# Attention that sums z1 before the matrix product, with residual and bias in one block and gate rows from SBUF

**Profile.** One profiled execution on the slowest core, in us unless ns is written; L12 is line 12 of the kernel. 1 busy time (PEld: TensorE's weight loads), 2 busy tenths in 40 slices (PEclk: granted clock), 3 DMA queues, 4 the chain that ended last, 5 costly groups with the idle time before them and its releaser, 6 DMA issues.

```text
span 156.9 us, 2446 instructions
## 1 busy us (share of the span) xinstructions
PE 134.3 (86%) x795; PEld 76.2 (49%) x795; DVE 101.8 (65%) x378; ACT 62.0 (40%) x132; POOL 41.7 (27%) x53
## 2 busy tenths in 40 slices
PE   0998894799999999999979699999899898899720
PEld 0985562588767562473912366572345222322320
DVE  3987566647989889969654978957967114620342
ACT  2114353043533226656326065442762625651500
POOL 4877785001620002220000400001930700000370
PEclk9999999699999999999999999999999999999975
DMA  4577847950000156000046600026620046600011
GB/s 104 119 221 219 233 146 198 312 215 4 0 0 0 58 170 183 5 2 0 13 138 206 191 0 0 8 59 200 205 78 0 8 130 206 215 22 0 0 59 46
DMA packets 7904, 15.58 MB, mean 99 GB/s; under 512 B 1732, under 2 KB 2500, under 8 KB 7876
## 3 DMA queue, kind: packets, MB, share of 16 engines
q1 hardware_dynamic: 6416, 10.51, 21.5%
q0 software_dynamic: 1280, 4.72, 10.4%
q10 hardware_dynamic: 196, 0.21, 0.5%
HBM read 14.77 MB, written 0.66 MB: 98 GB/s over the span
## 4 chain that ended last, share of the span: by engine, by line
PE 43%; DMA 18%; issue 17%; POOL 12%; DVE 5%; ACT 2%; SPq 1%; DVEq 0%; POOLq 0%
PE bank L638 10%; PE bank L650 8%; DMA win<-gate_rows 8%; POOL win L264 8%; PE bank L567 5%; DMA win<-in_emb,window_at 5%; PE bank L600 5%; DMA gate_rows<-gates_t 3%; POOL ln_rstd L271 3%; PE bank L549 2%; PE bank L643 2%; DVE gated L1019 2%; PE bank L616 2%; DMA out<-y_out 1%; PE bank L657 1%
## 5 line engine op out<-in xcount | busy, mean ns | idle before, releaser
L416 ACT ACTIVATE hidden<-bank 128x512 f32<-128x512 f32 x64 | 34.3, 600 | 33.8 <-PE bank L638 29.1
L638 PE MATMUL bank<-gated,w_sb 64*128 64x512 f32 x128 | 34.8, 626 | 3.8 <-DVE gated L1019 2.7
L271 POOL TENSOR_TENSOR ln_rstd<-ln_var,minus_half 128x4 f32<-128x4 f32 x12 | 13.5, 1123 | 90.9 <-DVE ln_var L918 90.9
L1019 DVE TENSOR_TENSOR gated<-win,z_t 128x512 f32<-128x512 f32 x30 | 20.5, 700 | 15.0 <-DMA win<-gate_rows 14.9
L650 PE MATMUL bank<-hidden,ffn_raw 128*64 128x512 f32 x128 | 29.7, 600 | 0.0
L638 PEld LDWEIGHTS bank<-gated,w_sb 64*128 64x128 f32 x128 | 11.8, 185 | 17.8 <-DVE gated L1019 10.5
L264 POOL DMA_INDIRECT win<-in_emb,window_at x16 | 16.8, 1051 | 5.7 <-issue 4.5
L650 PEld LDWEIGHTS bank<-hidden,ffn_raw 128*64 128x64 f32 x128 | 8.3, 136 | 19.0 <-issue 13.0
L600 PEld LDWEIGHTS bank<-hv,probs 128*128 128x128 f32 x128 | 14.6, 192 | 1.4 <-issue 1.4
L600 PE MATMUL bank<-hv,probs 128*128 128x65 f32 x128 | 15.0, 275 | 0.2
L549 PE MATMUL bank<-ident,win 128*128 128x128 f32 x64 | 10.4, 289 | 4.7 <-DMA win<-in_emb,window_at 4.6
(11 more groups left out here) (121 smaller groups left out, 176.6 us busy)
## 6 DMA issues: line engine op xcount, KB each, us to landing
win<-gate_rows SPq DMA_DIRECT2D x60, 128.0 KB, 3.0
ffn_raw<-in_ffn_cols SPq DMA_DIRECT2D x1, 544.0 KB, 10.9
last_sb<-in_last_rows SPq DMA_DIRECT2D x2, 260.0 KB, 6.7
w_sb<-in_w SPq DMA_DIRECT2D x1, 512.0 KB, 9.9
out<-y_out SPq DMA_DIRECT2D x4, 128.0 KB, 2.0
win<-in_emb,window_at POOLq DMA_INDIRECT x16, 4.0
turned_raw<-in_turned_small ACTq DMA_DIRECT2D x1, 176.5 KB, 3.5
conv_w<-in_conv_chunks SPq DMA_DIRECT2D x1, 160.0 KB, 2.8
```

The lines of the kernel that those rows point to most:

```text
L271: pool.tensor_tensor(t["rstd"][:, :], t["var"][:, :], minus_half[:, :], ALU.pow).then_inc(rstd_made[n], 1)
L416: act.activation(hidden[:, 2 * (n % HIDDEN_PAIRS) + a, :], up_banks[2 * (n % 2) + a][:, :], ACT.Relu).then_inc(hidden_made, 1)
L638: nc.tensor.matmul(up_banks[2 * (n % 2) + a][:, :], w1_sb[half, pair, :], gated[half, pair, :], start=True, stop=True).then_inc(up_ps, 1)
L1019: nc.vector.tensor_tensor(gated[:, pair, :], gate_rows_now, z2_t[b % 2][:, :], ALU.mult).then_inc(gated_made, 1)
```

**Starting point.**

| What | Value |
|---|---|
| Time, median of 3 runs | 158.99 us (158.42 to 161.02) |
| The profiled execution's own time | 158.73 us |
| Its span in the profile | 156.9 us |
| TensorE (PE) matmuls busy | 134.3 us, 86% |
| VectorE (DVE) busy | 101.8 us, 65% |
| ScalarE (ACT) busy | 62.0 us, 40% |
| GpSimd (POOL) busy | 41.7 us, 27% |
| Gate rows, DMA to win | 60 issues of 128 KB, 3.0 us to landing |
| VectorE idle ahead of the gated product, ended by that DMA | 14.9 us |
| TensorE idle ahead of the first expert product, ended by VectorE's gated product | 2.7 us |
| TensorE idle ahead of the windows' transposes, ended by the gathers | 4.6 us |

**Reference program.**

```python
def attention(inp, W, a):                       # inp = layernorm(h0), called z1 below
    h = inp @ W
    f1, f2 = h @ a1, h @ a2
    e = leaky_relu(f1[:, :, None] + f2[:, None, :], 0.01)
    return elu(softmax(e, axis=-1) @ h)

def ffn(x, gate_w, gate_b, w1, b1, w2, b2, gamma, beta):      # x = layernorm(h1), called z2
    topk_vals, topk_idx = top_k(x @ gate_w + gate_b, 2)
    topk_w = softmax(topk_vals)
    h = relu(einsum('bsh,ehf->bsef', x, w1) + b1)
    expert_out = einsum('bsef,efh->bseh', h, w2) + b2
    moe = sum(topk_w[..., None] * take(expert_out, topk_idx))
    return layernorm(x + moe) * gamma + beta

h0 = conv(emb[clip(ids + offsets)])
h1 = h0 + attention(layernorm(h0), W, a)
out = h1 + ffn(layernorm(h1), ...)
```

**Change tried.** The order of the attention's products changes. z1, not h, is scaled by the exponential (into `zv`, with the exponential in the place of the last of the 64 columns, since z1's columns add up to zero) and is the stationary operand; the probabilities move. Even key tiles add up in the upper and odd ones in the lower half of the bank, ScalarE copies the sums to SBUF, and one product per query tile with `att_w` (W without its last row, that row taken off the others, and a column that picks the denominator; both halves stacked) gives attention and denominator. The projection makes only the f2 column.

The residual and the second bias join one 128-row block, `first_w`: z2 is copied by GpSimd beside the gates, is turned with them, and one product with half the columns goes to each half of `down_bank`. The DRAM tensor is gone: each gate pair is spread from two partitions of `gates_t` by one DMA. All five instruction lists are reordered, among them the gathers (batch by batch), the weight loads (held until gather (3, 1) has landed rather than (2, 3)), and `rotate_weights`, now in two halves.

```diff
@@ SyncE
-            sp.wait_ge(gathered[2][TILES - 1], 16)
+            sp.wait_ge(gathered[3][1], 16)
...
             def load_gates(b):
                 sp.wait_ge(gates_t_made, b + 1)
-                sp.dma_start(gate_rows[b], gates_t[b % 2][0:E, :]).then_inc(gate_rows_out, 16)
-                sp.wait_ge(gate_rows_out, 16 * (b + 1))
                 for pair in range(SPREAD if b == 0 else 0, PAIRS):
                     if b > 0:
                         sp.wait_ge(gated_made, (b - 1) * PAIRS + pair + 1)
-                    for a in range(2):
-                        sp.dma_start(gate_bc[pair][a * H:(a + 1) * H, :], gate_rows[b, 2 * pair + a:2 * pair + a + 1, :].to_broadcast([H, SEQ])
-                                     ).then_inc(gate_in[pair], 16)
+                    rows = gates_t[b % 2][2 * pair:2 * pair + 2, :].unsqueeze(1).to_broadcast([2, H, SEQ])
+                    sp.dma_start(gate_bc[pair], rows).then_inc(gate_in[pair], 16)
@@ GpSimd
+            def keep_z2(b):
+                pool.wait_ge(z2_made, b + 1)
...
+                pool.tensor_copy(gates[:, :, H:2 * H], z2[b % 2][:, :, 0, :]).then_inc(z2_kept, 1)
@@ ScalarE
+            def copy_sums(b):
+                act.wait_ge(sums_ps, b + 1)
+                act.activation(sums_t[:, :], bank_b[:, :], ACT.Copy).then_inc(sums_made, 1)
@@ TensorE, project
                 for q in range(TILES):
-                    last = nc.tensor.matmul(small_nh(b)[:, q, :], z[0:H, q * PARTS:(q + 1) * PARTS], wh, start=True, stop=True)
-                last.then_inc(h_ps, 1)
+                    last = nc.tensor.matmul(f2_cols(b)[:, q:q + 1], z[0:H, q * PARTS:(q + 1) * PARTS], wf[0:H, 1, 0:1], start=True, stop=True)
+                last.then_inc(f2_cols_ps, 1)
@@ TensorE, attend
-                    for i in range(TILES):
-                        last = nc.tensor.matmul(att_ps[:, i, :], probs[:, j, i * PARTS:(i + 1) * PARTS], hv[b % 2][:, j, :],
-                                                start=(i == 0 and j == 0), stop=(i == TILES - 1 and j == TILES - 1),
-                                                skip_group_check=True)
+                    a = j % 2
+                    last = nc.tensor.matmul(bank_b[a * H:(a + 1) * H, :], zv[b % 2][:, j, :], probs[:, j, :], start=(j < 2), stop=(j >= 2))
+                last.then_inc(sums_ps, 1)
+
+            def weigh_sums(b):
+                pe.wait_ge(sums_made, b + 1)
+                for q in range(TILES):
+                    last = nc.tensor.matmul(att_ps[:, q, :], sums_t[:, q * PARTS:(q + 1) * PARTS], att_w[:, :], start=True, stop=True)
+                last.then_inc(att_done, 1)
@@ TensorE, turn_gates
                 pe.wait_ge(gates_made, b + 1)
+                pe.wait_ge(z2_kept, b + 1)
@@ TensorE, the first block of the second product
-            def begin_down(b):
-                if b > 0:
-                    pe.wait_ge(moe_made, b)
-                nc.tensor.matmul(down_bank[0:H, :], unfold[:, :], z2_t[b % 2][0:H, :], start=True, stop=False)
-                nc.tensor.matmul(down_bank[H:2 * H, :], b2_rows[H:2 * H, :], gates_t[b % 2][H:2 * H, :], start=True, stop=False)
+            def add_first_rows(b):
+                for a in range(2):
+                    now = slice(a * SEQ // 2, (a + 1) * SEQ // 2)
+                    nc.tensor.matmul(down_bank[a * H:(a + 1) * H, now], first_w, gates_t[b % 2][:, now], start=False, stop=False)
```

More of the change, by code:

```diff
@@ L5, with tower @@
 PARTS = 128
-def tower(nc, ids, id_row, emb, conv_chunks, turned_small, gate_att, rows_bc, w1, last_rows, ffn_cols, out):
+def tower(nc, ids, id_row, emb, conv_chunks, turned_small, gate_rows, att_rows, rows_bc, w1, last_rows, ffn_cols, out):
     f32, i32, u32 = mybir.dt.float32, mybir.dt.int32, mybir.dt.uint32
@@ L89, in tower @@
         exp_r = sb("exp_r", [PARTS, TILES])
-        hv = [sb(f"hv{n}", [PARTS, TILES, H + 1]) for n in range(2)]
+        zv = [sb(f"zv{n}", [PARTS, TILES, H]) for n in range(2)]
+        sums_t = sb("sums_t", [PARTS, SEQ])
         probs = sb("probs", [PARTS, TILES, SEQ])
@@ L163, in gates_loaded @@
             return b + (1 if pair >= SPREAD else 0)
-        ids_in, rows_in, edge_in, conv_in, turned_in, gate_wh_in, bc_in, w1_in, last_in, ffn_in = [
-            sem(n) for n in ("ids_in", "rows_in", "edge_in", "conv_in", "turned_in", "gate_wh_in", "bc_in", "w1_in",
+        ids_in, rows_in, edge_in, conv_in, turned_in, gate_w_in, bc_in, w1_in, last_in, ffn_in = [
+            sem(n) for n in ("ids_in", "rows_in", "edge_in", "conv_in", "turned_in", "gate_w_in", "bc_in", "w1_in",
                              "last_in", "ffn_in")]
@@ L182, in tower @@
         centred_made = [sem(f"centred_made{n}") for n in range(3)]
-        z1_made, z1_t_ps, z1_t_made, f2_ps, f1_ps, h_ps = [
-            sem(n) for n in ("z1_made", "z1_t_ps", "z1_t_made", "f2_ps", "f1_ps", "h_ps")]
+        z1_made, z1_t_ps, z1_t_made, f2_ps, f1_ps, f2_cols_ps = [
+            sem(n) for n in ("z1_made", "z1_t_ps", "z1_t_made", "f2_ps", "f1_ps", "f2_cols_ps")]
         f2_read, s_min_made, s_max_made, f2_diff_made, exp_a_made, exp_b_made, exp_r_made, exp_v_made = [
@@ L314, in _ @@
             gather(1, 2)
+            gather(1, 3)
             gather(2, 0)
-            gather(1, 3)
             gather(2, 1)
+            gather(2, 2)
             gather(2, 3)
+            gather(3, 0)
             gather(3, 1)
@@ L439, in _ @@
             copy_windows(2, 3)
-            save_h0(1)
+            exps(0)
             copy_windows(3, 0)
-            exp_negative_part(0)
[L443 to L447, removed]
+            copy_convolution(2)
+            copy_sums(0)
+            save_h0(2)
+            copy_windows(3, 2)
+            copy_last_rows(3)
+            copy_windows(3, 3)
+            exp_negative_part(0)
+            copy_z1(1)
+            exps(1)
             copy_z2(0)
-            copy_z1(1)
             exp_gap(0)
             copy_convolution(3)
+            copy_sums(1)
+            copy_gates(0)
             save_h0(3)
-            copy_gates(0)
-            exps(1)
+            exp_negative_part(1)
+            copy_z1(2)
             hide(0, 0)
-            exp_negative_part(1)
             hide(0, 1)
+            copy_z2(1)
             hide(0, 2)
-            copy_z1(2)
             hide(0, 3)
-            copy_z2(1)
+            exp_gap(1)
             hide(0, 4)
             hide(0, 5)
-            exp_gap(1)
-            hide(0, 6)
             exps(2)
             copy_gates(1)
+            copy_sums(2)
+            hide(0, 6)
+            exp_negative_part(2)
             hide(0, 7)
-            exp_negative_part(2)
+            copy_z1(3)
+            hide(1, 0)
             empty_down(0)
-            hide(1, 0)
-            copy_z1(3)
             hide(1, 1)
@@ L475, in _ @@
             hide(1, 2)
+            exp_gap(2)
             hide(1, 3)
+            exps(3)
             hide(1, 4)
-            exp_gap(2)
-            exps(3)
+            hide(1, 5)
             copy_gates(2)
-            hide(1, 5)
+            copy_sums(3)
             hide(1, 6)
+            exp_negative_part(3)
             hide(1, 7)
-            exp_negative_part(3)
+            empty_down(1)
             hide(2, 0)
@@ L615, in gate @@
                 for q in range(TILES):
-                    last = nc.tensor.matmul(logits_psum[:, q, :], z2_t[b % 2][0:H, q * PARTS:(q + 1) * PARTS], gate_w, start=True, stop=True)
+                    last = nc.tensor.matmul(logits_psum[:, q, :], z2_t[b % 2][0:H, q * PARTS:(q + 1) * PARTS], gate_w[:, :], start=True, stop=True)
                 last.then_inc(logits_ps, 1)
@@ L627, in spread_gates @@
                 for a in range(SPREAD):
-                    half = slice(a * H, (a + 1) * H)
-                    nc.tensor.matmul(spread_banks[a][:, :], spread[half, a, :], gates_t[0][half, :], start=True, stop=True).then_inc(spread_ps, 1)
+                    rows = slice(a * QUARTER, (a + 1) * QUARTER)
+                    nc.tensor.matmul(spread_banks[a][:, :], spread[rows, a, :], gates_t[0][rows, :], start=True, stop=True).then_inc(spread_ps, 1)
             def up(b, pair):
@@ L633, in up @@
                 pe.wait_ge(gated_made, n + 1)
+                if b == 0 and pair % (PAIRS // 2) == 0:
+                    pe.wait_ge(w1_made, 2 * (pair // (PAIRS // 2) + 1))
                 if n > 1:
@@ L648, in down @@
                 pe.wait_ge(hidden_made, 2 * n + 2)
+                if b > 0 and pair == 0:
+                    pe.wait_ge(moe_made, b)
                 for a in range(2):
                     last = nc.tensor.matmul(down_bank[a * H:(a + 1) * H, :], w2_sb[:, 2 * pair + a, :], hidden[:, 2 * (n % HIDDEN_PAIRS) + a, :],
-                                            start=False, stop=(pair == PAIRS - 1))
+                                            start=(pair == 0), stop=(pair == PAIRS - 1))
                 last.then_inc(down_ps, 1)
@@ L678, in _ @@
             weigh_scores()
```

(190 more changed lines are left out.)

159 lines of the change are left out of this document (79 added, 80 removed).

**Outcome.** New time over old: 2.355, so slower.

The changed kernel takes 373.01 us (median of 4 runs, 371.70 to 373.76), the kernel before 160.0 us beside it: a ratio of 2.355, with a 95% interval of 2.340 to 2.370. The ratio compares fast runs alone, without slow ones of the kernel before such as 166.57 us, and so is a little more than 373.01 over 160.0. It is slower by 213 us, far outside the forecast of 149 to 158.

The account below looks back on a forecast made before the run. The prediction took TensorE to set the pace from the first products onward. From 159.0 us it took 6, 1.5 and 0.5 us of savings and added 2.5 us of new waits: 153.5 us, between 149 and 158.

Parts of the forecast that it names:

- the one on the gate rows: Gate rows in the expert stage: losing the 3.23 us trip through DRAM, mostly hidden, was counted as 1.5 us saved.
- a slow broadcast out of two SBUF partitions: Gate rows: broadcast slower than from DRAM, every expert product waits, kernel near 164 us; chance 0.11 for any slower result.
- the shorter attention and first block: TensorE products: weighted sum, projection, residual and bias together 6 us less over four batches.
- weighted sum: Attention on TensorE: 32 passes of 3.52 us a batch become four wide and four small products, 2.70 us.
- Sums and matrix product: New weighted sum of one batch: four 512-column products, then four small ones, 2.70 us together.
- The first block: Residual and bias, 0.57 and 0.42 us on the chain: two products of half the columns take 0.5 us less.
- The one-column products: Projection's four small products shrink from 65 columns to one, weight loads stay: 0.15 us counted a batch.
- the gathers' order: Start of the kernel: holding weight loads longer may bring the last gathered windows forward by under 1 us.

**Why the prediction was wrong.**

**What made the kernel slow.** The gate rows' DMA runs into two limits, one behind the other. (The gate rows are the rows of gates that are spread over 64 partitions each; every expert product waits for its own.) Its source begins with a dimension of 2, and so two DMA engines carry it: with that form alone, still from DRAM, the kernel before went from 158.76 to 259.39 us at 51 GB/s. And both source rows lie behind the same door of SBUF, a way out that a group of partitions shares, which gave about 27 GB/s to two engines: with the change's DMA alone the kernel before took 394.7 us. The gate rows are 30 transfers of 256 KB, 7.9 MB; at 26 to 28 GB/s they need 281 to 302 us, and from the first issue at 52.9 us to the last gated product at 353.1 us the kernel after takes 300 us, at 27 GB/s. That is what made it long. In the kernel before the same stage, 52.4 to 133.4 us, takes 81 us. With the DRAM route put back, and all the rest of the change kept, the kernel took 149.65 us.

**The door sets the time here, the engines would set the next one.** With two DMAs for each pair of experts, each from one partition, 14 instead of 2 engines were busy (a DMA share of 0.88 against 0.12), and the kernel still took 329.32 us. With one DMA a pair, but its two rows 17 partitions apart, it took 242.33 us, at 49 GB/s (one row of each pair holds zeros then, the bytes are the same); with 33 apart, 376.95 us. The Trainium skill's page "SBUF — State Buffer", section "Door 1: The DMA port swizzle", states that four neighbouring partitions and the four 32 further share one of 16 ports, and puts a port at 27.2 GB/s. These runs agree, at 24 to 28 GB/s with the rows on neighbouring partitions or 33 apart; the kernel with two DMAs a pair came to 32 GB/s, somewhat over that figure, but only by its bursts when the source moves from four rows to the next four: between them it ran at 28 GB/s. Its page "DMA: Bandwidth & Descriptors", section "Rules for kernel authors", says that an outermost dimension of c below 16 confines a DMA to at most c engines. The traces agree, with shares of 0.11 to 0.14 of 16, 1.8 to 2.2 engines, in which the other DMAs of the same stretches are counted too.

**The prediction's step that failed** is the one on the gate rows: "The gate rows lose their trip through DRAM ... so I count 1.5 us". It priced the store that goes away and took over the spreading transfer at its old speed. That transfer moves 256 KB a pair, eight times the 32 KB of a batch's store, and both its source and its form had changed: 27 GB/s where 180 to 200 had been. The prediction did name a slow broadcast out of two SBUF partitions as the way to lose, and put it at 164 us. That rival was right in its mechanism, and its size was off by a factor of some 40: a loss of 5 us against 213. The record gives no working for the 164. A bound was at hand: the kernel before spread 7.9 MB at 180 to 200 GB/s, 40 us of transfers in an 81 us stage; the transfer can be slower by a factor of two before it sets the pace, and at a seventh of the rate it needs some 290 us.

**The products: right in direction, over-estimated.** The forecast was 6 us less of TensorE work from the shorter attention and first block. With the DRAM route put back, TensorE's busy time went from 134.3 to 130.7 us, 3.6 us. The changed products themselves account for 3.1 us over four batches: weighted sum 15.0 to 13.6 us (9.2 for the sums, 4.4 for the product with the matrix), projection 4.0 to 3.8, first block 4.3 to 2.8. Sums and matrix product take 1.89 + 1.11 = 3.0 us together against the forecast 2.70, and 3.7 where VectorE's four probability tiles, 2.74 us, set the pace, against 3.52 to 3.72 for the old sum. The first block came as forecast: 0.43 to 0.49 us passed from its first product to the next one behind it, against 0.99 us before. The one-column products saved hardly anything: seven of their eight passes took 0.67 to 0.78 us, against 0.73 for seven old ones with 65 columns. The term most over-estimated is the weighted sum: 1.4 us saved of 3.3 forecast.

**The order: under-estimated.** The prediction gave it "under 1 us" for the gathers. The first 28.2 us of the kernel before, of the changed kernel and of the changed kernel with the DRAM route (us; busy us and instructions of PE, PEld, DVE, ACT, POOL; TensorE's granted clock; DMA share; GB/s):

```profile
0.00:28.20 28.20, 19.28 (x141) 14.78 (x141) 19.08 (x81) 8.74 (x20) 19.46 (x28) 1.00 0.66 178
```

```profile
0.00:28.20 28.20, 23.60 (x174) 18.42 (x175) 18.94 (x86) 9.47 (x20) 20.34 (x29) 1.00 0.69 183
```

```profile
0.00:28.20 28.20, 23.46 (x157) 18.55 (x159) 17.50 (x84) 8.60 (x19) 19.25 (x28) 0.88 0.63 176
```

At a clock of 1.00 the change fits 174 passes, 23.60 busy us, where there had been 141 and 19.28: over 4 us of products moved forward into time in which TensorE had waited. The profiled run with the DRAM route shows as much busy time but only 157 passes, at a clock of 0.88, so a part of that time is slow clock. Its span fell by 9.2 us against the kernel before, 3.6 of it busy time and 5.6 idle time, 4.2 of these in the first 28.2 us. That the gathers' order and the held-back weight loads did it is likely but not shown: no run took them apart.

**The clock made it worse but did not cause it.** In the gate stage the granted clock was 0.61 of full speed, mostly the level of 1.2 GHz, and an expert pass took 1035 instead of 626 ns. It fell after TensorE had been left idle: busy for 0.27 us between 60.0 and 64.7 us at a clock of 0.91, then 0.50 in the next 10 us. But VectorE waited for the DMA before every one of the 30 gated products, 235.7 us, and the two DMA engines were hardly ever without work (0.12 x 16 = 1.9 over the 300 us), so a TensorE at full clock would mostly have waited longer in its turn. No run held the clock up.

**What to carry to other kernels.**

Before a broadcast's source moves from DRAM to SBUF, price the transfer anew by bytes over rate, with the rate of the door (the way out that a group of partitions shares) behind which the source row lies, and not by the hop that is saved: here one door gave about 27 GB/s where DRAM gave 180 to 200. Read the DMA share together with the GB/s: a low share with a low rate means few engines, a high share with a low rate means that they share something narrow, and mending the first can leave the second. Before savings of a few us on the critical engine are added up, the one part that changes a transfer's form has to be bounded, since a queue that falls behind takes the whole stage with it.

**What the runs showed of the hardware.**

About two DMA engines (shares of 0.11 to 0.14 of 16) carried a transfer whose source was 2 x 64 x 512, whatever memory it came from: 51 GB/s from DRAM, 49 GB/s from two SBUF partitions 17 apart, and 24 to 28 GB/s from two partitions that were neighbours or 33 apart. Fourteen busy engines, each transfer reading one SBUF row, reached 32 GB/s.

The packets say the same. A DMA packet of 2 KB, one row, took 84 ns at the median with two engines and a source in DRAM or rows 17 apart, 151 to 159 ns with neighbours, 162 ns with rows 33 apart, and 1084 ns where some 14 engines drew on one door. The door's rate stayed; the engines behind it only waited longer.

The two-DMA kernel's rate was not even. The GB/s of its 40 slices:

```profile
GB/s 118 223 233 186 94 0 16 28 35 28 41 27 40 27 37 27 39 27 37 30 37 27 39 28 39 27 38 29 14 21 27 35 27 41 27 38 27 49 16 16
```

It goes from 27 to about 40 and back. Each transfer took 15.4 us to land and was issued every 4.7 us, so three are under way at once. Most of the time they read the same four rows, and at every fourth transfer some of them read the next four: those are the bursts of 48 to 58 GB/s. Between them the rate is that of the one-DMA form, 28 GB/s, so the bursts are what lifts this form above it.

Reading SBUF rows that lay 17 partitions apart cost nothing over DRAM with the same two engines: 49 against 51 GB/s.

The issuing engine is held up with the transfers. SyncE's issue instruction took 0.6 us at the median while the gate rows moved at 180 to 200 GB/s, 4.9 us at 49 GB/s and 9.7 us at 27 GB/s; 256 KB need 5.3 and 9.7 us at those two rates. The output stores suffer with it: the four of them took 8.6 us to land at the median, against 2.0 us in the kernel before.
